# Top-64 attention on one core: narrow last round, its final counts on ScalarE, range marks on GpSimd, operand copy in quarters, Newton slope 0.0123

### What is the reference?

```python
def _topk_attention(Q, K, V, topk):           # b=32, h=16, s=256, d=16, topk=64
    scores = jnp.einsum('bhqd,bhkd->bhqk', Q, K) / jnp.sqrt(jnp.asarray(d, Q.dtype))
    topk_scores, topk_idx = jax.lax.top_k(scores, topk)
    probs = jax.nn.softmax(topk_scores, axis=-1)
    sel = gather(V, topk_idx)
    return jnp.einsum('bhqk,bhqkd->bhqd', probs, sel)
...
x = x + jnp.tanh(g_xattn[0]) * _L0_xattn_ref(_layernorm(x, axis=-1), ctx_1024, ctx_1024, ...)
x = x + jnp.tanh(g_ffn[0]) * _L0_ffn_ref(_layernorm(x, axis=-1), ...)   # x_q and k_q in float8_e4m3fn
```

### What does the change do?

- SLOPE of the Newton step goes from 0.0115 / 2 to 0.0123 / 2.
- The last round's four wide tiles (12 to 15) become narrow: no count on VectorE, a fused compare-and-multiply for each tile in place of count plus one 1024-wide mask operation.
- ScalarE makes final counts of 8 tiles of each section in place of 4: four in round 0, four in round 1, none in round 2.
- The last three operations of the range check (on 128x2 values) move from VectorE to GpSimd.
- GpSimd's copy of the operands by head (96 x 4096, bf16) is issued as four copies of a quarter.

```diff
-SLOPE = 0.0115 / 2
+SLOPE = 0.0123 / 2
...
-WIDE = ((0, 1, 2, 3), (6, 7, 8, 9), (12, 13, 14, 15))
-NARROW = ((4, 5), (10, 11), ())
+WIDE = ((0, 1, 2, 3), (6, 7, 8, 9), ())
+NARROW = ((4, 5), (10, 11), (12, 13, 14, 15))
+SCALAR_FINALS = ((4, 5, 12, 13), (10, 11, 14, 15), ())
...
-FINAL = 45
+FINAL = 44
...
-                nc.gpsimd.tensor_copy((qs, ks)[k][u][0:SPLITS].rearrange("d h j t -> d j h t"),
-                                      rows[:].rearrange("d j (h t) -> d j h t", t=D)).then_inc((s_qh, s_kh)[k], 1)
+                for j in range(0, NJ, NJ // 4):
+                    ins = nc.gpsimd.tensor_copy((qs, ks)[k][u][0:SPLITS, :, j:j + NJ // 4, :].rearrange("d h j t -> d j h t"),
+                                                rows[:, j:j + NJ // 4, :].rearrange("d j (h t) -> d j h t", t=D))
+                ins.then_inc((s_qh, s_kh)[k], 1)
...
                 nc.gpsimd.tensor_tensor(xq_sb[:], ysum_sb, magic_sb[:], ALU.subtract).then_inc(s_q, 1)
+                pool.wait_ge(s_nan, 2 * b + 2)
+                carry(pool)
+                nc.gpsimd.tensor_scalar(nanrow[:], rowmax[:], 464.0, 3.0e38, ALU.is_gt, ALU.mult).then_inc(s_nn, 1)
+                pool.wait_ge(s_nn, 3 * b + 1)
+                carry(pool)
+                nc.gpsimd.tensor_scalar(nanrow[:], nanrow[:], 3.0e38, None, ALU.mult).then_inc(s_nn, 1)
+                pool.wait_ge(s_nn, 3 * b + 2)
+                carry(pool)
+                nc.gpsimd.tensor_tensor(rowmax[:], nanrow[:], nanrow[:], ALU.subtract).then_inc(s_nn, 1)
...
-                for t in NARROW[r]:
-                    ins = nc.scalar.activation(act_junk[:, t % JUNK, :], score_sb[:, slot, t, :], ACT.Sign, scale=-1.0,
+                for k, t in enumerate(SCALAR_FINALS[r]):
+                    ins = nc.scalar.activation(act_junk[:, k, :], score_sb[:, slot, t, :], ACT.Sign, scale=-1.0,
                                                bias=X[slot % 2][:, 0, t:t + 1], accum_out=final_count[:, t:t + 1])
...
-                        if NARROW[r]:
+                        if SCALAR_FINALS[r]:
...
-                dve.wait_ge(s_fin, base + QUARTER)
-                scores = score_sb[:, slot, wide[0]:wide[0] + QUARTER, :]
-                nc.vector.scalar_tensor_tensor(masked[:], masked[:], -BIG, scores,
-                                               ALU.mult, ALU.add).then_inc(s_fin, 1)
+                if wide:
+                    dve.wait_ge(s_fin, base + QUARTER)
+                    scores = score_sb[:, slot, wide[0]:wide[0] + QUARTER, :]
+                    nc.vector.scalar_tensor_tensor(masked[:], masked[:], -BIG, scores,
+                                                   ALU.mult, ALU.add).then_inc(s_fin, 1)
                 yield
-                dve.wait_ge(s_fin, base + QUARTER + 1)
-                carry(dve)
-                for k, t in enumerate(wide):
-                    nc.vector.max(following[:, t, 1:], masked[:, k, :]).then_inc(s_fin, 1)
+                if wide:
+                    dve.wait_ge(s_fin, base + QUARTER + 1)
+                    carry(dve)
+                    for k, t in enumerate(wide):
+                        nc.vector.max(following[:, t, 1:], masked[:, k, :]).then_inc(s_fin, 1)
+                    base += 2 * QUARTER + 1
                 yield
-                base += 2 * QUARTER + 1
                 if narrow:
...
-                nc.vector.tensor_scalar(by_scalar, by_scalar, -0.5, TOK / 2, ALU.mult, ALU.add).then_inc(s_fin, 1)
+                nc.vector.tensor_scalar(by_scalar, by_scalar, -0.5, TOK / 2, ALU.mult, ALU.add)
+                nc.vector.tensor_scalar(final_count[:, 12:], final_count[:, 12:], -0.5, TOK / 2,
+                                        ALU.mult, ALU.add).then_inc(s_fin, 1)
...
                 nc.vector.tensor_reduce(rowmax[:], yabs_sb, AX.X, ALU.max).then_inc(s_nan, 1)
-                dve.wait_ge(s_nan, 5 * b + 2)
-                nc.vector.tensor_scalar(nanrow[:], rowmax[:], 464.0, 3.0e38, ALU.is_gt, ALU.mult).then_inc(s_nan, 1)
-                dve.wait_ge(s_nan, 5 * b + 3)
-                nc.vector.tensor_scalar(nanrow[:], nanrow[:], 3.0e38, None, ALU.mult).then_inc(s_nan, 1)
-                dve.wait_ge(s_nan, 5 * b + 4)
-                nc.vector.tensor_tensor(rowmax[:], nanrow[:], nanrow[:], ALU.subtract).then_inc(s_nan, 1)
+                dve.wait_ge(s_nan, 2 * b + 2)
...
-                dve.wait_ge(s_nan, 5 * b + 5)
+                dve.wait_ge(s_nn, 3 * b + 3)
```

More of the change, by code:

```diff
@@ L302, in build @@
         s_nan = sem("range_checked")
+        s_nn = sem("range_marks_made")
         s_add = sem("magic_added")
@@ L968, in guide_counts @@
                         act.wait_ge(s_thr, GUIDES * i + r + 1)
-                        act.wait_ge(s_fc, at(4 * (i - 1) + 2 * r))
+                        act.wait_ge(s_fc, at(8 * (i - 1) + 4 * r))
                     act.wait_ge(s_cnt, at(GT * (GUIDES * i + r) + t - JUNK + 1))
@@ L1230, in start_thresholds @@
                 carry(dve)
-                dve.wait_ge(s_fc, at(4 * (i - 1)))
+                dve.wait_ge(s_fc, at(8 * (i - 1)))
                 carry(dve)
@@ L1344, in final_thresholds @@
             def final_thresholds(i, slot):
-                base = FINAL * i + 36
+                base = FINAL * i + 35
                 by_scalar = final_count[:, 4:].rearrange("p (a t) -> p a t", t=6)[:, :, 0:2]
-                dve.wait_ge(s_fc, 4 * i + 4)
+                dve.wait_ge(s_fc, 8 * i + 8)
                 carry(dve)
@@ L1477, in prepare_rounding @@
                 magnitude(yabs_sb, y_sb[:]).then_inc(s_nan, 1)
-                dve.wait_ge(s_nan, 5 * b + 1)
+                dve.wait_ge(s_nan, 2 * b + 1)
                 nc.vector.tensor_reduce(rowmax[:], yabs_sb, AX.X, ALU.max).then_inc(s_nan, 1)
-                dve.wait_ge(s_nan, 5 * b + 2)
-                nc.vector.tensor_scalar(nanrow[:], rowmax[:], 464.0, 3.0e38, ALU.is_gt, ALU.mult).then_inc(s_nan, 1)
-                dve.wait_ge(s_nan, 5 * b + 3)
-                nc.vector.tensor_scalar(nanrow[:], nanrow[:], 3.0e38, None, ALU.mult).then_inc(s_nan, 1)
-                dve.wait_ge(s_nan, 5 * b + 4)
-                nc.vector.tensor_tensor(rowmax[:], nanrow[:], nanrow[:], ALU.subtract).then_inc(s_nan, 1)
+                dve.wait_ge(s_nan, 2 * b + 2)
             def finish(b, p, masked_free):
```

### Where does the old version spend its time?

How to read it: one execution, slowest core, us unless ns; L and a number is a source line. 1 busy time by engine, 2 the same in 40 slices (tenths; PEclk the granted TensorE clock), 3 DMA queues, 4 the chain that set the end, 5 groups by cost and what they waited for, 6 DMA issues and landing times. The chain is left out here.

```text
span 3017.5 us, 56335 instructions
## 1 busy us (share of the span) xinstructions
PE 1434.2 (48%) x9104; PEld 920.2 (30%) x9104; DVE 2564.5 (85%) x10738; ACT 2500.6 (83%) x8774; POOL 1007.2 (33%) x1204
## 2 busy tenths in 40 slices
PE   3345555445544545433445445554445345445443
PEld 2123333333322333322333233332233233233321
DVE  1688899888989898888888889988988888898884
ACT  1679999799988899957989799998799699697982
POOL 5223343233434233422333334332343233232112
PEclk8556676666666776666766576766666676666656
DMA  4323333223333323232223333323233223232111
GB/s 69 48 39 64 61 57 59 49 57 63 68 57 52 62 57 63 55 54 42 54 56 66 57 65 56 63 57 61 53 61 64 44 52 63 46 65 44 36 37 33
DMA packets 451929, 166.76 MB, mean 55 GB/s; under 512 B 245616, under 2 KB 451440, under 8 KB 451520
## 3 DMA queue, kind: packets, MB, share of 16 engines
q1 hardware_dynamic: 451136, 162.38, 30.2%
q0 software_dynamic: 384, 0.33, 0.1%
HBM read 102.57 MB, written 59.24 MB: 54 GB/s over the span
## 5 line engine op out<-in xcount | busy, mean ns | idle before, releaser
L971 ACT ACTIVATE act_junk<-score_sb,X 128x256 int8<-128x256 f32 x3072 | 1522.1, 509 | 141.3 <-DVE X L1293 60.2
L971 ACT ACTIVATION_READ_ACCUMULATOR act_junk<-score_sb,X 128x1 f32 x3072 | 621.9, 202 | 0.0
L1006 ACT ACTIVATE unfit<-score_sb,thr 128x256 bf16<-128x256 f32 x1024 | 431.1, 514 | 169.5 <-DVEq L1444 169.5
L759 PE MATMUL ps_s<-ks,qs 96*128 96x256 bf16 x1024 | 231.8, 347 | 610.6 <-DVE score_sb L1179 600.6
L773 PE MATMUL ps_e<-qs,ks 99*128 99x256 bf16 x1024 | 348.9, 352 | 275.1 <-ACT unfit L1006 185.5
L1179 DVE TENSOR_SCALAR_CACHE_REDUCE score_sb<-ps_s 128x256 f32<-128x256 f32 x1024 | 397.9, 411 | 16.3 <-PE ps_s L759 10.8
L777 PE MATMUL ps_e<-dropb,unfit 128*128 128x128 bf16 x2048 | 350.4, 270 | 0.0
L1015 ACT ACTIVATE pT_sb<-ps_e 128x512 f32<-128x512 f32 x512 | 302.6, 592 | 51.6 <-PE ps_e L777 50.9
L794 PE MATMUL ps_o<-pT_sb,v_aug 128*32 128x256 f32 x2048 | 285.9, 499 | 110.2 <-ACT pT_sb L1015 59.2
L567 POOL CAST split<-proj 128x512 bf16<-128x512 f32 x64 | 46.5, 727 | 862.8 <-ACT proj L955 862.3
L1317 DVE TENSOR_SCALAR_CACHE_REDUCE masked<-score_sb,X 128x256 f32<-128x256 f32 x768 | 318.8, 470 | 13.9 <-DVE x_res L1497 8.4
(11 more groups left out here) (181 smaller groups left out, 3843.5 us busy)
## 6 DMA issues: line engine op xcount, KB each, us to landing
rows<-q_scr SPq DMA_DIRECT2D x192, 128.0 KB, 5.0
rows<-k_scr SPq DMA_DIRECT2D x192, 128.0 KB, 4.9
o_scr<-o_sb SPq DMA_DIRECT2D x128, 128.0 KB, 2.8
q_scr<-split SPq DMA_DIRECT2D x32, 384.0 KB, 2.7
k_scr<-split SPq DMA_DIRECT2D x32, 384.0 KB, 2.7
x_in<-in_x SPq DMA_DIRECT2D x32, 256.0 KB, 2.8
ctx_sb<-in_ctx SPq DMA_DIRECT2D x32, 256.0 KB, 3.0
v_scr<-proj SPq DMA_DIRECT2D x32, 256.0 KB, 5.9
```

The costliest lines, as they stand in the source:

```text
L759: ins = nc.tensor.matmul(ps_s[:, n % 2, jh * TOK:(jh + 1) * TOK], qs[u][0:SPLITS, h, 8 * jh:8 * jh + 8, :].rearrange("d j t -> d (j t)"), ...
L971: ins = nc.scalar.activation(act_junk[:, t % JUNK, :], score_sb[:, slot, t, :], ACT.Sign, scale=-1.0, bias=X[slot % 2][:, 0, t:t + 1], acc ...
L1006: ins = nc.scalar.activation(unfit[:, n % MASKS, jh, :], score_sb[:, slot, t, :], ACT.Relu, scale=-1.0, bias=thr[:, slot, t:t + 1])
```

### How fast was the old version?

| what | value |
|---|---|
| median of 3 runs | 3022.32 us |
| profiled execution, its own time | 3019.36 us |
| span of the profile | 3017.5 us |
| VectorE (DVE) busy | 2564.5 us, 85% |
| ScalarE (ACT) busy | 2500.6 us, 83% |
| TensorE (PE) busy | 1434.2 us, 48% |
| GpSimd (POOL) busy | 1007.2 us, 33% |
| span for one of the 64 sections | 47.1 us |

### What did the forecast say?

Neither VectorE nor ScalarE was taken to bound the kernel alone; ScalarE would become the longer side. About +15 us there, -25 us for shorter settled-tile waits and -17 us for the slope gave -27 us: 2995 us, range 2925 to 3065.

### What happened to the run time?

Change in run time: -0.19%.

The changed kernel takes 3020.28 us (12 runs, 3015.13 to 3025.45) beside 3026.6 us for the kernel before on the same chips (12 runs): a ratio of 0.9981, 95% interval 0.9972 to 0.9990. That is 6 us less, where 27 us less was forecast.

What follows compares the result with a forecast made beforehand.

Steps and rivals of the forecast that it cites:

- all of VectorE's savings: VectorE's work over the span: narrow form, range marks and quartered copy, less new holds by the second copy, net about -125 us.
- 125 us of work on ScalarE: ScalarE, rounds 0 and 1: 4 added counts of 0.49 us in 64 sections, +125 us.
- 110 of its 141 us of threshold waits: ScalarE's waits for thresholds: a faster VectorE removes about 110 us of 141 us.
- +15 us: ScalarE as the longer side: +125 us of work less about 110 us of threshold waits, about +15 us.
- its slope term: Settled tiles, roughly 12 us each where ScalarE waits: the new slope leaves one or two fewer, -17 us.
- the range marks: Range marks leave VectorE, 1.9 us in each of 32 batches, mostly a 128x2 subtraction: -60 us.
- the shorter form: VectorE, four unhindered tiles: narrow about 3.0 us against 4.1 us wide, in 64 sections: -70 us.
- quarters of the copy in the round where two narrow operations met it: VectorE beside GpSimd's copy: quarters cut the hold from 3.79 us to about 1 us: -90 us.
- four more that would meet the second copy: VectorE, last round: four narrow operations meet the second copy's quarters, up to 3 us in each batch: +95 us.
- earlier and fewer tiles together: ScalarE's waits for settled tiles: -25 us from an earlier VectorE, -17 us from one or two tiles fewer.

### Why was the prediction wrong?

The forecast was 2995 us, 27 us less, and the measured change is 6 us less. The direction was right, and the time lies within the range. The size was wrong, because two terms were mis-sized, one that costs and one that gains, and they hid each other in part. That the kernel came out faster at all is owed to the slope: it was worth 49 us where 17 were forecast.

**Main cause: the move of the last four tiles (narrow form, their counts on ScalarE) costs 64 us, and it eats what the rest gives.** With those tiles put back (wide, counted on VectorE), the kernel takes 2952.07 us, 0.9769 of the kernel before, where the whole change gives 0.9981. The prediction had set this move and all of VectorE's savings into one sum: 125 us of work on ScalarE, less 110 of its 141 us of threshold waits, which a faster VectorE would remove, so +15 us. This is the step that failed. The totals of the work came out as forecast: ScalarE's busy time rose by 119 us and VectorE's fell by 123 us (by luck, see below). But only 68 us of threshold waits went (141 to 73), where 110 us were forecast. With the slope put back, which leaves the rest of the change alone, the kernel is 1.44% slower than the kernel before (3064.93 us), some 43 us more, where the prediction without its slope term came to 10 us less; about 12 of the 43 us are one settled tile more than the kernel before had.

**Why so little of ScalarE's work was absorbed: the chain runs through ScalarE in one half of a batch and for the most part through VectorE in the other.** The prediction compared whole-span totals of both engines. Adding the moved counts a second time on ScalarE, and nothing else, cost 84 us for 122 us of work; adding six MAX8 (the operation that gives the 8 highest scores) a section on VectorE cost 83 us for 128 us. Split by place, ScalarE's added counts in the first group of each batch cost 53 of 62 us, those in the second about 31 of 60; VectorE's added MAX8 cost 15 of 55 us in the first group and about 68 of 73 in the second, which also holds VectorE's moments, its residual updates and the key sums. These prices are good to some 5 to 8 us each. Were VectorE's price the same everywhere, its first group would have cost about half of the 83 us; the 15 us measured rule that out. The trace shows the change from one to the other as VectorE's wait before it takes the counts of the first group's last round:

```profile
DVE X L1268 <- ACT act_junk L984: 209.8, 71, 8.2
...
1575.21 0.18 DVE L1268 TENSOR_TENSOR X<-aim,count 128x16 f32<-128x16 f32 x1 [4.76 <-ACT act_junk L984]
```

150.7 of these 209.8 us lie in that round, and so do 30.1 us in which VectorE waits for ScalarE to free a score buffer. In the kernel before it was 69.4 of 99.6 us: the imbalance stood there before the change, under totals that showed slack on both engines. Half of the added counts fell into the group where ScalarE's work shows almost in full. And of what VectorE lost, the range marks (45 us of busy time) lay in the first group, and were worth 5 us, within what the ratios can tell from nothing. The prediction had counted them as 60 us of its VectorE sum.

**The narrow form against the copy.** The prediction had -70 us from the shorter form, -90 us from quarters of the copy in the round where two narrow operations met it, and +95 us from four more that would meet the second copy. By the first and the last of these the move of the tiles would have added 25 us to VectorE; it took 25.7 us away. Both holds were sized too large, and one gain was set to the wrong cause. In the last round of the second group the quarters held 59 narrow operations, for 42 us in all, not 95; with the copy whole it was 27 operations for 86 us, as one operation of a group of four waits for the copy and the rest run free. In the round with two of them the pair fell from 4.76 to 1.74 us, but not through the quarters: in the changed kernel the pair runs ahead of the copy, and with the copy whole it took 1.73 us. With the last four tiles put back the pair meets the copy again, so the move of the tiles shifted the two against each other. In that kernel the quarters do what was predicted: they held 25 operations for 17 us in all, where the whole copy of the kernel before held 23 for 74 us. In the changed kernel the quarters took 34 us of busy time from VectorE, not 90, and their measured worth in time is 27 us.

The Trainium skill, "SBUF — State Buffer", section "SBUF: two separate sides", says of the port pair that VectorE and GpSimd share that whichever starts first keeps it for its whole instruction. The trace agrees: beside a copy of 3.79 us the two narrow operations, 0.87 us together when nothing holds them, took 4.76 us.

**VectorE's total came out by luck.** The prediction had 125 us less busy time for VectorE, and 122.6 us were measured. Undone one by one, the parts were 25.7 us for the move of the tiles (25 us the other way predicted), 34 for the quarters (90 predicted), 45 for the range marks (60 predicted) and 31 for the four settled tiles fewer, which the prediction had left out of this sum.

**The slope.** The prediction expected one or two settled tiles fewer, 12 us each, so -17 us. The price was right: four tiles for 49 us. The number was not: 12 tiles after the change, against 16 with the old slope in the changed kernel and 15 in the kernel before. Where the 16th comes from was not followed up. This missed gain hid most of the missed cost. The wait for settled tiles fell from 169.5 to 112.8 us, 57 us where the prediction had about 42 for earlier and fewer tiles together.

**Do the parts add up?** Slope -49, move of the tiles +64, quarters -27, marks -5: -17 us, against -6 measured. Each was measured by undoing it alone. The gap of 11 us is no larger than the error of four such differences; whether the parts also overlap isn't settled.

### What carries over to other kernels?

Where two engines hand work to each other in a ring, sum their waits by place within the period before moving work between them: the totals of a span can show slack on both engines while each sets the pace in its own part. Here 122 us moved to ScalarE for 26 us off VectorE could pay only where VectorE was the later engine, and half of it went where it was not. And a change in several parts that comes out at nothing should be taken apart: one part here was worth -49 us and another +64 us.

### What did the runs show of the hardware?

- Accumulating Sign activations of 128x256 start every 0.49 us while ScalarE is busy, but their recorded mean went from 509 to 530 ns between the two kernels; the group's busy time (1522.1 and 1533.3 us for 3072) rose by 0.7% only. The busy time, not the mean, is what such a group costs. Activations of the same shape without an accumulator start 0.40 us apart: six of the mask activations took 2.51 us.
- Cutting GpSimd's copy of 96x4096 bf16 in four made it longer: all else the same, 32 query copies took 118.9 us whole and 138.8 us in quarters, and 32 key copies 117.6 and 140.4 us. One whole query copy mostly took 3.79 us, and a quarter 1.04 us when nothing held it. GpSimd is idle for two thirds of the span, and no run tested whether its longer copies cost time.
- Two-input operations hold each other in both directions. The 128x2 subtraction of the range marks took 1100 ns or more on VectorE, each time beside a GpSimd subtraction of 1.27 us; moved to GpSimd it took 893 ns or more in the 20 cases beside a VectorE compare-and-mask of 1.23 us, which reads two tiles, and 195 ns in the other 12.
- With the copy whole, ScalarE waited 14.3 us for the transfer that loads the denominators before it may write its next output part, and 42.7 us with quarters. The quarters alone don't explain it: with quarters and six more MAX8 a section it was 16.3 us.
- TensorE's mean granted clock was 0.66 in the kernel before and 0.624 in the changed one, and its busy time rose from 1434.2 to 1528.1 us, with no difference in its work. The kernel with the tiles put back had 0.644 and was 64 us faster. TensorE is half idle, and no run tested whether its clock has a share in the time.
